# Carrying the late keys' sums in the log domain in a stick-breaking attention layer

## The chip, the cores and the metric

The kernel is one launch on one core of a Trainium2 chip. It holds a whole decoder of twelve layers: the residual `x` (8 batches of 256 tokens, 128 wide, float32) stays in SBUF while one layer after the other runs. The metric is the device time of the core in microseconds. The engines are named as the profile names them: PE is TensorE (PEld are its weight loads), ACT is ScalarE, DVE is VectorE, POOL is GpSimd.

## The reference, cut to what matters

The change touches one layer, the second attention layer (`L1_attn`), which uses stick-breaking weights in place of a softmax:

```python
def _sb_attention(x, Wq, Wk, Wv, Wo):              # NUM_HEADS = 16, d = 8
    q, k, v = ...                                  # (b, h, n, d) from x @ W.T
    logits = jnp.einsum('bhid,bhjd->bhij', q, k) * scale
    mask = jnp.triu(jnp.ones((n, n), dtype=bool), 0)
    log_z = jnp.where(mask, jnp.float32(-100000.0), jax.nn.log_sigmoid(logits))
    log_beta = jnp.where(mask, jnp.float32(0.0), jax.nn.log_sigmoid(-logits))
    total = jnp.sum(log_beta, axis=-1, keepdims=True)
    re_cum_log_beta = total - jnp.cumsum(log_beta, axis=-1)
    att = jnp.exp(log_z + re_cum_log_beta)
    o = jnp.einsum('bhij,bhjd->bhid', att, v)
    rem = 1.0 - jnp.sum(att, axis=-1)
    o = o + rem[..., None] * v
    o = o.transpose(0, 2, 1, 3).reshape(b, n, e)
    return o @ Wo.T
```

So the weight of query i on key j < i is exp(logit - the sum of softplus(logit) over the keys j, j+1, ..., i-1). What is left to 1 goes to the query's own value.

## The kernel before, in words

`stick_heads` (L1255) computes this layer for 8 batches. The 256 keys are cut into 128 early and 128 late ones. Keys stand on partitions, and queries of several heads stand beside each other on the free axis. A step works on two PSUM banks of 128x512 (`psL`, called a = 0 and 1). A batch has 6 steps in two halves of eight heads. The first step of a half (kk = 0) holds the late keys against the late queries, of four heads in each bank. The other two (kk = 1, 2) hold the early keys against all 256 queries, of two heads in each bank.

The way of one step s through the engines:

- PE, `logits(s)` (L1404 or L1407, then the mask by L1411 or L1415) fills the banks with the logits.
- DVE, `clamp(s)` (L1623) copies them, cut at 40, into `soft`, a ring of three steps.
- ACT, `soften(s)` (L1556, L1559) takes exp and ln(1 + ...) in place.
- DVE, `settle(s)` (L1628) takes the maximum with the logits, which completes the softplus.
- PE, `remains(s)` (L1422) multiplies by `neg_tri`, a lower triangle of -1, and adds to the banks: the sums over the keys of the same block of 128.
- ACT (L1585) takes exp into `probs`.
- PE, `weigh(b, r)` (L1439 for early keys, L1443 for late keys) multiplies with the values, whose slots also hold a column of ones, into the bank `psO`.

The factor that the late keys put on the weights of the early ones for late queries is not in these exponentials. The kernel keeps two partial results, `raw` (early keys) and `late` (late keys) (`keep_raw`, L1550 and L1551 on ACT, once per half), spreads the sums of weights of both over the value rows (`spread_sums`, L1453 and L1454 on PE), and puts them together afterwards. DVE makes `left` (L1636) and `rest` (L1638). POOL makes yT = raw - rest (L1329), left = left * yT (L1332) and yT = late - left (L1334) for the late queries. PE projects (L1462) and DVE adds to `x` and takes the next layer's statistics (L1644 to L1650).

Nothing is planned at run time: each engine runs its list in program order, and semaphores hold it. On PE the loop at L1487 issues `remains(s)`, `logits(s + 2)`, and then a share of the other work that depends on the place p of the step in its batch (L1492 to L1515): queries and `weigh(b - 1, 2)` at p = 0, values and `weigh(b - 1, 3)` at p = 1, `spread_sums(b - 1)` at p = 2, `weigh(b, 0)` at p = 3, `weigh(b, 1)` and `project(b - 1)` at p = 4, a transpose of the next input at p = 5. ACT runs `soften(s + 1)` and then the exponentials of step s (L1574), DVE `settle(s + 1)` and then `clamp(s + 2)` (L1662).

After the last step the chain is serial: exponentials, `weigh(7, 2)`, `weigh(7, 3)`, `keep_raw`, `spread_sums(7)`, `weigh_rest(7)`, POOL, `project(7)`, `settle_x(7)`. Then the next layer (`L1x`, `lone_head`) starts.

## Time and profile before

| | us |
|---|---|
| Median of 3 runs | 1724.22 (1717.46, 1724.22, 1724.46) |
| The profiled execution, its own time | 1717.46 |
| Its span in the profile | 1715.7 |
| PE busy over the span | 1318.8 (77%) |
| ACT, DVE, POOL busy | 918.6, 949.8, 412.0 |
| `stick_heads`, first logits to the last addition to `x` | 452.3 to 683.7 |

The profiled execution was the lowest of the three. The busy share is a mean over twelve layers with different limits, so it says little about this change. What counts is the stretch from 452 to 684 us in which `stick_heads` runs. A PE matmul record in a timeline row is `start, duration, engine, line, operation, out<-in, rows*columns of weights, shape of the moving operand, count`. The weights come from one operand and the data that stream past them from the other. One f32 matmul of the code leaves two records (and two weight loads), one bf16 matmul leaves one.

### The profile page before, as it was taken

Reading aid. Unit: us, or ns where it says so; the run is one execution under the profiler, and the core shown is the slowest. Engines: PE = TensorE matmul, PEld = TensorE weight load, DVE = VectorE, ACT = ScalarE, POOL = GpSimd, SP = SyncE. Lnnn points to the kernel's source line nnn. Section 1 sums busy time; section 2 is a strip of 40 time slices with the busy share of each in tenths; the row PEclk is TensorE's granted clock in tenths of the full one; section 3 lists DMA queues with packets and bytes.
Section 4 is the critical chain, followed back from the end, with each engine's and each line's share of the span. In section 5 each row is a group of like instructions: output and inputs, shape, how many; then the busy total and the mean of one; then the engine's idle time right before and its main releaser. Section 6 shows DMA issues by size and latency. Waiting matters only on the chain. (4 is left out here: it accounts for less than half of the span.)

```text
span 1715.7 us, 27748 instructions
## 1 busy us (share of the span) xinstructions
PE 1318.8 (77%) x9025; PEld 805.2 (47%) x9025; DVE 949.8 (55%) x3716; ACT 918.6 (54%) x2209; POOL 412.0 (24%) x505
## 2 busy tenths in 40 slices
PE   5888888877899998959987877774182677887574
PEld 3455555544444443544564554463162544444464
DVE  4577777764366665553123766656123666666432
ACT  2678888762387775623412766642020476766232
POOL 5433333210312221100004332003353042210134
PEclk9889999998999999968997998985595889989687
DMA  7900000000000000000005000000222000000012
GB/s 212 140 2 2 2 2 1 2 1 1 1 1 1 1 1 1 1 1 1 1 1 181 1 2 1 2 1 22 67 58 77 13 8 13 14 8 1 10 58 79
DMA packets 60262, 42.32 MB, mean 25 GB/s; under 512 B 13188, under 2 KB 54120, under 8 KB 60120
## 3 DMA queue, kind: packets, MB, share of 16 engines
q1 hardware_dynamic: 54752, 32.42, 8.0%
q0 software_dynamic: 3552, 7.33, 1.3%
q8 instruction: 74, 1.21, 0.3%
q10 hardware_dynamic: 1816, 0.81, 0.2%
q14 instruction: 68, 0.56, 0.1%
HBM read 25.88 MB, written 14.66 MB: 24 GB/s over the span
## 5 line engine op out<-in xcount | busy, mean ns | idle before, releaser
L791 ACT ACTIVATE L0a_e<-L0a_e,L0a_neg_max 128x256 f32<-128x256 f32 (+1 forms) x512 | 190.6, 447 | 19.6 <-DVE L0a_neg_max L867 19.6
L678 PE MATMUL L0a_psE<-ident,L0a_e 128*128 128x128 f32 x768 | 119.4, 284 | 16.8 <-DVE L0a_probs L876 8.1
L1215 DVE CUSTOM_DVE_ANT_0 L3x_e<-L3x_psS,L3x_mask_rows 128x256 f32<-128x256 f32 x256 | 92.9, 420 | 64.5 <-PE L3x_psS L1075 64.5
L678 PEld LDWEIGHTS L0a_psE<-ident,L0a_e 128*128 128x128 f32 x768 | 85.7, 143 | 72.5 <-issue 38.4
L1163 ACT ACTIVATE L3x_e<-L3x_e,L3x_neg_max 128x256 f32<-128x256 f32 x256 | 110.7, 502 | 11.9 <-DVE L3x_neg_max L1215 11.9
L791 ACT ACTIVATE L2a_e<-L2a_e,L2a_neg_max 128x128 f32<-128x128 f32 (+1 forms) x256 | 95.2, 445 | 32.7 <-DVE L2a_neg_max L867 32.7
L1083 PE MATMUL L3x_psE<-ident,L3x_e 128*128 128x128 f32 x512 | 80.8, 289 | 28.9 <-DVE scores_L_experts_L L1225 14.5
L567 POOL TENSOR_SCALAR L0a_km<-L0a_kT,quad_rows 128x256 f32<-128x256 f32 x64 | 57.9, 922 | 158.3 <-ACT L0a_kT L784 158.3
L867 DVE CUSTOM_DVE_ANT_0 L2a_e<-L2a_psS,causal_rows 128x128 f32<-128x128 f32 (+1 forms) x256 | 75.9, 352 | 35.6 <-PE L2a_psS L668 30.2
L867 DVE CUSTOM_DVE_ANT_0 L0a_e<-L0a_psS,trinity 128x128 f32<-128x128 f32 (+1 forms) x256 | 75.2, 353 | 35.7 <-PE L0a_psS L668 31.7
L867 DVE CUSTOM_DVE_ANT_0 L0a_e<-L0a_psS,causal_rows 128x128 f32<-128x128 f32 (+1 forms) x256 | 75.3, 353 | 34.7 <-PE L0a_psS L668 31.1
L1422 PE MATMUL L1a_psL<-L1a_soft,neg_tri 128*128 128x512 f32 x192 | 92.9, 606 | 0.9 <-DVE L1a_soft L1628 0.9
L1083 PEld LDWEIGHTS L3x_psE<-ident,L3x_e 128*128 128x128 f32 x512 | 57.3, 145 | 71.9 <-ACT L3x_e L1163 53.5
L1628 DVE TENSOR_TENSOR L1a_soft<-L1a_soft,L1a_psL 128x512 f32<-128x512 f32 x96 | 61.7, 684 | 50.2 <-ACT L1a_soft L1559 50.0
L799 ACT COPY L0a_probs<-L0a_psE 128x512 f32<-128x512 f32 x96 | 55.2, 575 | 44.0 <-PE L0a_psE L678 43.8
L876 DVE COPY L0a_probs<-L0a_psE 128x512 f32<-128x512 f32 x96 | 66.0, 688 | 8.5 <-PE L0a_psE L678 7.7
L678 PE MATMUL L2a_psE<-ident,L2a_e 128*128 128x128 f32 x384 | 63.3, 300 | 9.0 <-DVE L2a_probs L876 5.6
L1623 DVE TENSOR_SCALAR L1a_soft<-L1a_psL 128x512 f32<-128x512 f32 x96 | 61.6, 684 | 12.7 <-PE L1a_psL L1411 8.9
L692 PE MATMUL L0a_psO<-L0a_probs,L0a_v 128*32 128x256 f32 x512 | 46.3, 437 | 27.8 <-DVE x_resid L889 27.8
L1556 ACT ACTIVATE L1a_soft<-L1a_soft 128x512 f32<-128x512 f32 x96 | 57.4, 633 | 13.0 <-DVE L1a_soft L1623 12.9
L678 PEld LDWEIGHTS L2a_psE<-ident,L2a_e 128*128 128x128 f32 x384 | 47.5, 153 | 31.9 <-ACT L2a_e L791 21.5
L1171 ACT COPY scores_L_experts_L<-L3x_psE 128x512 f32<-128x512 f32 x64 | 36.6, 572 | 42.1 <-PE L3x_psE L1083 42.1
(649 smaller groups left out, 3111.2 us busy)
## 6 DMA issues: line engine op xcount, KB each, us to landing
L2f_rows<-packed_rows SPq DMA_DIRECT2D x8, 325.0 KB
packed_rows<-zeros SPq DMA_DIRECT2D x1, 2560.0 KB, 30.5
experts_L_L<-in_L_ffn_w_dram SPq DMA_DIRECT2D x1, 2048.0 KB, 8.2
unpacked_rows<-zeros SPq DMA_DIRECT2D x1, 2048.0 KB, 20.0
scores_L_experts_L<-in_L_ffn_w_dram SPq DMA_DIRECT2D x1, 2048.0 KB, 8.2
L2f_back_rows<-unpacked_rows SPq DMA_DIRECT2D x16, 128.0 KB, 2.6
L3x_mask_rows<-in_mask_Bx1xSxS_ff_dram SPq DMA_DIRECT2D x8, 256.0 KB, 2.7
sorted_rows<-zeros SPq DMA_DIRECT2D x1, 1472.0 KB, 19.0
```

Source lines behind the costliest of these rows:

```text
L567: last = nc.gpsimd.tensor_scalar(km[:, b % 3, j, :], kT[:, b % 3, :], w["rows4"][:, j:j + 1], None, ALU.mult)
L678: last = nc.tensor.transpose(psE[i % 2][:, c * P:(c + 1) * P], e[:, i % RING, c * P:(c + 1) * P], mem.ident[:])
L791: last = nc.scalar.activation(at, at, ACT.Exp, bias=neg[:, i % RING, j:j + 1], scale=-1.0)
L867: last = nc.vector.tensor_tensor_reduce(out=e[:, i % RING, at], in0=psS[r][:, at], in1=hidden, scale=-scale, scalar=MOST, op0=ALU.add, op1 ...
L876: nc.vector.tensor_copy(kept_at(i), turned_exp(i)).then_inc(s_kept_dve, 1)
L1083: last = nc.tensor.transpose(psE[i % 2][:, c * P:(c + 1) * P], e[:, i % RING, c * P:(c + 1) * P], mem.ident[:])
L1163: last = nc.scalar.activation(at, at, ACT.Exp, bias=neg[:, i % RING, j:j + 1], scale=-1.0)
L1215: last = nc.vector.tensor_tensor_reduce(out=e[:, i % RING, j * S:(j + 1) * S], in0=psS[r][:, j * S:(j + 1) * S], in1=mrow[:, b % 2, t, :], ...
L1422: nc.tensor.matmul(bank(s, a)[:], w["neg_tri"][:], soft(s, a), start=False, stop=True, skip_group_check=True).then_inc(s_acc, 1)
L1556: nc.scalar.activation(soft(s, a), soft(s, a), ACT.Exp).then_inc(s_exp, 1)
L1623: nc.vector.tensor_scalar(soft(s, a), bank(s, a)[:], 40.0, None, ALU.min).then_inc(s_min, 1)
L1628: nc.vector.tensor_tensor(soft(s, a), soft(s, a), bank(s, a)[:], ALU.max).then_inc(s_soft, 1)
```

## The change

The sum over the late keys now enters the early keys' banks before the exponential, so no part has to be put together afterwards.

- A matrix `neg_ones` (128x128, all -1) is built by POOL at the start of the kernel, one memset between existing ones.
- `remains(s)` at kk > 0 issues a second matmul for each bank: `neg_ones` times the softplus of the late keys of the same two heads (256 columns) is added to the columns of the late queries. The order becomes neg_tri and neg_ones for a = 0, then both for a = 1.
- `soft` becomes two tiles: `soft_far` (late keys, kept for the whole half, one per half) and `soft_near` (early keys, two slots). The waits of `clamp` follow.
- `weigh(b, r)` now does, for four heads of each half of `psO` (r = 2 * half + odd), first the early and then the late keys into the same columns, 8 matmuls per r as before. It waits for the exponentials of bank a = odd only.
- `late`, `left` and what makes them go away: the copy L1551, the matmul L1454, DVE's L1636, POOL's L1332 and L1334. `keep_raw` runs once per batch and copies 512 columns at once.

```diff
         def soft(s, a):
-            return softs[:, s % 3, a, :]
+            b, half, kk = place(s)
+            return far[:, half, a, :] if kk == 0 else near[:, kk - 1, a, :]
...
-                    nc.gpsimd.tensor_tensor(yT[:], raw[:], rest[:], ALU.subtract).then_inc(shares, 1)
-                    pool.wait_ge(s_left, b + 1)
-                    pool.wait_ge(shares, 2 * b + 1)
-                    nc.gpsimd.tensor_tensor(left[:], left[:], yT[:, :, P:S], ALU.mult).then_inc(shares, 1)
-                    pool.wait_ge(shares, 2 * b + 2)
-                    nc.gpsimd.tensor_tensor(yT[:, :, P:S], late[:], left[:], ALU.subtract).then_inc(s_yT, 1)
+                    nc.gpsimd.tensor_tensor(yT[:], raw[:], rest[:], ALU.subtract).then_inc(s_yT, 1)
...
                 def remains(s):
+                    b, half, kk = place(s)
                     for a in range(2):
                         pe.wait_ge(s_soft, 2 * s + a + 1)
-                        nc.tensor.matmul(bank(s, a)[:], w["neg_tri"][:], soft(s, a), start=False, stop=True,
-                                         skip_group_check=True).then_inc(s_acc, 1)
+                        last = nc.tensor.matmul(bank(s, a)[:], w["neg_tri"][:], soft(s, a), start=False, stop=kk == 0, skip_group_check=True)
+                        if kk > 0:
+                            at = bank(s, a)[:].rearrange("p (a q) -> p a q", a=2)
+                            later = far[:, half, a, (2 * kk - 2) * P:2 * kk * P].rearrange("p (a q) -> p a q", a=2)
+                            last = nc.tensor.matmul(at[:, :, P:S], w["neg_ones"][:], later, start=False, stop=True, skip_group_check=True)
+                        last.then_inc(s_acc, 1)
 
                 def weigh(b, r):
-                    half, t = divmod(r, 2)
-                    if t == 0:
-                        pe.wait_ge(s_prob, 2 * (STEPS * b + HALF_STEPS * half + 3))
-                        pe.wait_ge(s_v, b + 1)
-                        if half == 1:
-                            pe.wait_ge(s_raw, 2 * b + 1)
-                        elif b >= 1:
-                            pe.wait_ge(s_left, b)
-                    for odd in range(2):
+                    half, odd = divmod(r, 2)
+                    pe.wait_ge(s_prob, 2 * (STEPS * b + HALF_STEPS * half + 2) + odd + 1)
+                    pe.wait_ge(s_v, b + 1)
+                    if r == 0 and b >= 1:
+                        pe.wait_ge(s_raw, b)
+                    for t in range(TPB):
                         for j in range(4):
...
                 def spread_sums(b):
-                    pe.wait_ge(s_raw, 2 * b + 2)
+                    pe.wait_ge(s_raw, b + 1)
...
-                    nc.tensor.matmul(psO[:, 0:2 * P], w["spread"][:], late[:], start=True, stop=True).then_inc(s_late, 1)
...
-                def keep_raw(b, half):
-                    act.wait_ge(s_pv, 4 * b + 2 * half + 2)
+                def keep_raw(b):
+                    act.wait_ge(s_pv, 4 * (b + 1))
...
-                    nc.scalar.copy(raw[:, half, :], psO[:, 0:S])
-                    nc.scalar.copy(late[:, half, :], psO[:, S:S + P]).then_inc(s_raw, 1)
+                    nc.scalar.copy(raw[:], O).then_inc(s_raw, 1)
...
-                    if p == 4:
-                        keep_raw(b, 0)
...
-                    dve.wait_ge(s_late, b + 1)
-                    nc.vector.tensor_scalar(left[:], psO[:, 0:2 * P].rearrange("p (a q) -> p a q", a=2), 1.0, None,
-                                            ALU.subtract).then_inc(s_left, 1)
```

PE in the middle of the layer, at p = 2 of a batch (the step that also spreads the sums), before; `soft` is the softplus, `qm` the queries, `kT` the keys:

```order
L1422 MATMUL L1a_psL<-L1a_soft,neg_tri 128x512 x2
L1407 MATMUL L1a_psL<-L1a_qm,L1a_kT 128x512 x2
L1415 MATMUL L1a_psL<-strict,identb 128x2x128 x2
L1453 MATMUL L1a_psM<-L1a_raw,spread_sums 128x512
L1454 MATMUL L1a_psO<-L1a_raw_late,spread_sums 128x256
```

The same place with the change:

```order
L1418 MATMUL L1a_psL<-L1a_soft_near,neg_tri 128x512
L1422 MATMUL L1a_psL<-L1a_soft_far,neg_ones 128x2x128
L1418 MATMUL L1a_psL<-L1a_soft_near,neg_tri 128x512
L1422 MATMUL L1a_psL<-L1a_soft_far,neg_ones 128x2x128
L1402 MATMUL L1a_psL<-L1a_qm,L1a_kT 128x512 x2
L1410 MATMUL L1a_psL<-strict,identb 128x2x128 x2
L1451 MATMUL L1a_psM<-L1a_raw,spread_sums 128x512
```

Two matmuls of 256 columns came in behind the two triangles, and one of 256 columns at the end of the step went away.

PE at the end of the layer, after the last logits, before:

```order
L1422 MATMUL L1a_psL<-L1a_soft,neg_tri 128x512 x2
L1439 MATMUL L1a_psO<-scores_L_experts_L,L1a_v 32x256 x8
L1443 MATMUL L1a_psO<-scores_L_experts_L,L1a_v 32x128 x8
L1453 MATMUL L1a_psM<-L1a_raw,spread_sums 128x512
L1454 MATMUL L1a_psO<-L1a_raw_late,spread_sums 128x256
L1462 MATMUL L1a_psM<-L1a_wo_rows,L1a_yT 128x128 x4
```

The same place with the change:

```order
L1418 MATMUL L1a_psL<-L1a_soft_near,neg_tri 128x512
L1422 MATMUL L1a_psL<-L1a_soft_far,neg_ones 128x2x128
L1418 MATMUL L1a_psL<-L1a_soft_near,neg_tri 128x512
L1422 MATMUL L1a_psL<-L1a_soft_far,neg_ones 128x2x128
L1436 MATMUL L1a_psO<-scores_L_experts_L,L1a_v 32x256 x4
L1440 MATMUL L1a_psO<-scores_L_experts_L,L1a_v 32x128 x4
L1436 MATMUL L1a_psO<-scores_L_experts_L,L1a_v 32x256 x4
L1440 MATMUL L1a_psO<-scores_L_experts_L,L1a_v 32x128 x4
L1451 MATMUL L1a_psM<-L1a_raw,spread_sums 128x512
L1459 MATMUL L1a_psM<-L1a_wo_rows,L1a_yT 128x128 x4
```

The 16 value matmuls are the same in number and width, but stand in two groups by bank a, and the second spreading matmul is gone.

## Rows read from the trace of the kernel before

**Rows 1.** The instructions on the tile psL: duration min/median/max in ns, first and last start
```profile
L1404 PE MATMUL L1a_psL<-L1a_qm,L1a_kT x64: 587/640/692, 452.3 to 656.9; 32*128 32x512 f32 x64
```

**Rows 2.** Busy time by stretch: from:to length, busy us of each engine, granted clock, DMA
```profile
475.00:670.00 195.00, 195.00 (x1066) 82.03 (x1067) 130.06 (x234) 155.36 (x315) 37.28 (x41) 1.00 0.00 1
```

**Rows 3.** Groups by line, 475 to 660 us, PE: busy us, mean ns, idle before
```profile
L1422 PE MATMUL L1a_psL<-L1a_soft,neg_tri 128*128 128x512 f32 x168 | 81.4, 607 | 0.7 <-DVE L1a_soft L1628 0.7
L1454 PE MATMUL L1a_psO<-L1a_raw_late,spread_sums 128*128 128x256 f32 x12 | 3.6, 379 | 0.0
```

**Rows 4.** The same view of ACT
```profile
L1556 ACT ACTIVATE L1a_soft<-L1a_soft 128x512 f32<-128x512 f32 x84 | 50.3, 633 | 10.8 <-DVE L1a_soft L1623 10.7
L1559 ACT ACTIVATE L1a_soft<-L1a_soft 128x512 f32<-128x512 f32 x82 | 46.7, 621 | 0.0
L1585 ACT ACTIVATE scores_L_experts_L<-L1a_psL 128x512 f32<-128x512 f32 x84 | 45.2, 594 | 0.0
L1550 ACT COPY L1a_raw<-L1a_psO 128x256 f32<-128x256 f32 x14 | 5.2, 372 | 15.7 <-PE L1a_psO L1443 15.7
```

**Rows 5.** Timeline of PE inside the layer: start us, duration us, then the instruction
```profile
546.22 0.59 PE L1374 MATMUL L1a_psM<-L1a_hT,wT_L_attn_Wk 128*128 128x256 f32 x2
546.74 1.07 PE L1439 MATMUL L1a_psO<-scores_L_experts_L,L1a_v 128*32 128x256 f32 x16
547.74 1.98 PE L1422 MATMUL L1a_psL<-L1a_soft,neg_tri 128*128 128x512 f32 x4
...
555.48 1.02 PE L1453 MATMUL L1a_psM<-L1a_raw,spread_sums 128*128 128x512 f32 x2
556.34 0.59 PE L1454 MATMUL L1a_psO<-L1a_raw_late,spread_sums 128*128 128x256 f32 x2
556.77 1.88 PE L1422 MATMUL L1a_psL<-L1a_soft,neg_tri 128*128 128x512 f32 x4
...
565.91 1.16 PE L1462 MATMUL L1a_psM<-L1a_wo_rows,L1a_yT 128*128 128x128 f32 x8
566.90 1.88 PE L1422 MATMUL L1a_psL<-L1a_soft,neg_tri 128*128 128x512 f32 x4
```

**Rows 6.** Timeline of PE at the start of the layer
```profile
467.09 1.98 PE L1422 MATMUL L1a_psL<-L1a_soft,neg_tri 128*128 128x512 f32 x4 [0.19 <-DVE L1a_soft L1628]
...
474.93 1.98 PE L1422 MATMUL L1a_psL<-L1a_soft,neg_tri 128*128 128x512 f32 x4 [0.67 <-DVE L1a_soft L1628]
```

**Rows 7.** Timeline of all engines at the end of the layer
```profile
670.69 1.88 PE L1422 MATMUL L1a_psL<-L1a_soft,neg_tri 128*128 128x512 f32 x4
...
673.26 1.07 PE L1439 MATMUL L1a_psO<-scores_L_experts_L,L1a_v 128*32 128x256 f32 x16 [0.69 <-ACT scores_L_experts_L L1585]
...
675.43 1.12 PE L1453 MATMUL L1a_psM<-L1a_raw,spread_sums 128*128 128x512 f32 x2 [0.66 <-ACT L1a_raw_late L1551]
...
677.12 0.42 DVE L1636 TENSOR_SCALAR L1a_left<-L1a_psO 128x256 f32<-128x256 f32 x1 [5.00 <-PE L1a_psO L1454]
677.47 0.68 DVE L1638 SCALAR_TENSOR_TENSOR L1a_rest<-L1a_psM,L1a_vT 128x512 f32<-128x512 f32 x1
678.23 1.26 POOL L1329 TENSOR_TENSOR L1a_yT<-L1a_raw,L1a_rest 128x512 f32<-128x512 f32 x1 [10.85 <-DVE L1a_rest L1638]
679.63 0.72 POOL L1332 TENSOR_TENSOR L1a_left<-L1a_left,L1a_yT 128x256 f32<-128x256 f32 x1
...
681.21 2.08 PE L1462 MATMUL L1a_psM<-L1a_wo_rows,L1a_yT 128*128 128x128 f32 x8 [4.22 <-POOL L1a_yT L1334]
683.32 0.42 DVE L1644 TENSOR_TENSOR x_resid<-x_resid,L1a_psM 128x256 f32<-128x256 f32 x1 [5.17 <-PE L1a_psM L1462]
```

**Rows 8.** Busy time by stretch around the layer's end
```profile
676.00:680.00 4.00, 0.98 (x4) 0.34 (x2) 1.02 (x2) 0.00 (x0) 1.63 (x2) 1.00 0.00 0
...
682.00:694.00 12.00, 7.00 (x21) 3.98 (x19) 3.93 (x11) 4.93 (x9) 2.52 (x3) 0.50 0.00 0
```

**Rows 9.** Timeline of POOL behind the constants at the kernel's start
```profile
30.72 0.61 POOL L548 TENSOR_TENSOR L0a_h<-x_resid,mean_var 128x256 f32<-128x256 f32 x1 [9.41 <-ACT rstd L762]
```

More of the change, by code:

```diff
@@ L288, in _ @@
                                                    base=HD - 1, pattern=[[HD, H]], channel_multiplier=-1))
+                steps.step(nc.gpsimd.memset(w["neg_ones"][:], -1.0))
                 steps.step(nc.gpsimd.memset(w["neg_tri"][:], -1.0))
@@ L1276, in stick_heads @@
         v, vT = sb("v", [P, 3, TPB * H * SLOT]), sb("vT", [P, 3, 2, S])
-        softs = sb("soft", [P, 3, 2, 512])
+        far, near = sb("soft_far", [P, 2, 2, 512]), sb("soft_near", [P, 2, 2, 512])
         probs = probs_at.rearrange("p (f a k n) -> p f a k n", f=2, a=2, k=3)
-        raw, late, rest, yT = sb("raw", [P, 2, S]), sb("raw_late", [P, 2, P]), sb("rest", [P, 2, S]), sb("yT", [P, 2, S])
-        left = sb("left", [P, 2, P])
+        raw, rest, yT = sb("raw", [P, 2, S]), sb("rest", [P, 2, S]), sb("yT", [P, 2, S])
         wo_rows, wv_nat, wv_rows = sb("wo_rows", [P, 2, P]), sb("wv_nat", [P, P]), sb("wv_rows", [P, 2, P])
@@ L1283, in stick_heads @@
         psO, psM = ps("psO"), ps("psM")
+        O = psO[:].rearrange("p (a q) -> p a q", a=2)
         scales, consts = sem("scales"), sem("consts")
@@ L1291, in stick_heads @@
         s_acc, s_prob, s_pv = sem("log_filled"), sem("probs_ready"), sem("pv_done")
[L1292 to L1295 removed]
+        s_raw, s_den, s_rest, s_yT, s_out, s_x = (sem("raw_ready"), sem("sums_spread"), sem("rest_ready"), sem("yT_ready"),
+                                                  sem("out_done"), sem("x_done"))
         chain = sem("dve_chain")
@@ L1435, in weigh @@
+                def weigh(b, r):
+                    half, odd = divmod(r, 2)
[4 more added lines that the diff above has]
+                    for t in range(TPB):
                         for j in range(4):
-                            at = (t * H + 8 * half + 4 * odd + j) * SLOT - 16 * odd
+                            at = (t * H + 4 * r + j) * SLOT - 16 * odd
@@ L1437, in weigh @@
                             rows = slice(32 * j, 32 * j + 32)
                             if t == 0:
-                                last = nc.tensor.matmul(psO[rows, 0:S], v[:, b % 3, at:at + 32],
-                                                        probs[:, half, odd, j // 2, (j % 2) * S:(j % 2) * S + S],
-                                                        start=odd == 0, stop=odd == 1, skip_group_check=True)
-                            else:
-                                last = nc.tensor.matmul(psO[rows, S:S + P], v[:, b % 3, at:at + 32], probs[:, half, odd, 2, j * P:(j + 1) * P],
-                                                        start=odd == 0, stop=odd == 1, skip_group_check=True)
+                                nc.tensor.matmul(O[rows, half, :], v[:, b % 3, at:at + 32],
+                                                 probs[:, half, odd, j // 2, (j % 2) * S:(j % 2) * S + S],
+                                                 start=odd == 0, stop=False, skip_group_check=True)
+                            else:
+                                last = nc.tensor.matmul(O[rows, half, P:S], v[:, b % 3, at:at + 32],
+                                                        probs[:, half, odd, 2, j * P:(j + 1) * P],
+                                                        start=False, stop=odd == 1, skip_group_check=True)
@@ L1583, in _ @@
                         if b >= 1:
-                            act.wait_ge(s_pv, 4 * (b - 1) + 2 * half + (2 if kk == 0 else 1))
+                            act.wait_ge(s_pv, 4 * (b - 1) + 2 * half + a + 1)
                         nc.scalar.activation(probs[:, half, a, (kk + 2) % 3, :], bank(s, a)[:], ACT.Exp).then_inc(s_prob, 1)
                     if p == 1 and b > 0:
-                        keep_raw(b - 1, 1)
-                    if p == 4:
-                        keep_raw(b, 0)
+                        keep_raw(b - 1)
                     if p == 3 and b + 2 < B:
@@ L1593, in _ @@
                         keep_h(b + 3)
-                keep_raw(B - 1, 1)
+                keep_raw(B - 1)
             @block.vector
@@ L1618, in clamp @@
                 def clamp(s):
+                    b, half, kk = place(s)
                     for a in range(2):
                         dve.wait_ge(s_z, 2 * s + a + 1)
-                        if s >= 3:
+                        if kk == 0 and b >= 1:
+                            dve.wait_ge(s_acc, 2 * (s - STEPS + 2) + a + 1)
+                        if kk > 0 and s >= 3:
                             dve.wait_ge(s_acc, 2 * (s - 3) + a + 1)
@@ L3187, in decoder @@
         w["place"], w["spread"] = sb("place_rows", [P, 2, P]), sb("spread_sums", [P, P])
-        w["neg_tri"], w["ones"], w["earlier"] = (sb(n, [P, P]) for n in ("neg_tri", "ones", "earlier"))
+        w["neg_tri"], w["neg_ones"], w["ones"], w["earlier"] = (sb(n, [P, P]) for n in ("neg_tri", "neg_ones", "ones", "earlier"))
         w["count"], w["count_int"] = sb("count_from_one", [P, GN]), sb("count_int", [P, GN], I32)
```

4 lines of the change are left out of this document (removed).

## The prediction
> **What bounds the kernel now.** I first looked for the stretch that the change can touch, with the view of one tile (`psL` of this layer): `stick_heads` runs from its first logits at 452.3 us [rows 1] to the addition to `x` at 683.3 us [rows 7]. Then I read the busy times by stretch inside it. From 475 to 670 us PE is busy for 195.00 of 195.00 us at a granted clock of 1.00, while ACT has 155.36 and DVE 130.06 [rows 2]. A busy PE is not yet a bound PE, since the ends of matmuls are modelled and overlap the next start. So the third view was the groups by line, for the idle time before each. PE's 168 records of the triangle waited 0.7 us in all for DVE's softplus [rows 3], and no other PE group of that view between 475 and 660 us has idle time. The other engines do wait: ACT 10.7 us for the clamp and 15.7 us for the value matmuls [rows 4]. The fourth view, the timeline of PE, has to settle it by starts alone. A spreading matmul of 512 columns starts at 555.48, the one of 256 columns at 556.34, the next triangle at 556.77 [rows 5]. That is 0.86 and 0.43 us, exactly in the ratio of the columns, so there are no stalls hidden in the durations. PE streams columns without a pause through the middle of this layer, and what is added there is paid in full. At the layer's end it is otherwise: from about 671 to 683 us each engine waits for another [rows 7].
>
> **The price of one added matmul.** The new matmul is f32, 128x128 weights, 256 columns moving. The kernel before has that form: L1454, 0.43 us from start to start for its two records (556.34 to 556.77) [rows 5]. Its recorded mean of 379 ns a record [rows 3] holds the drain, which overlaps, and is not the price. From above, L1374 is the same form in front of weights of another shape: 546.22 to 546.74, 0.52 us [rows 5]. From below nothing in a saturated PE makes it cheaper than its columns, so 0.427 (half of the 512 pair, 0.86, rounded down) is the low end. I take 0.43: the neighbours of the new matmul are 128x128 f32 weights on both sides for three of four, as at L1454. The output columns lie in two runs of 128 instead of one, and the mask matmul L1415 already writes in this way.
>
> The Trainium skill's page "TensorE: Matmul & The Clock Gate", section "Back-to-back issue gap", says that in a stream of load and matmul pairs the spacing is set by both, and that narrow matmuls are spaced wider than their columns. That rule speaks against the change, as it trades no wide matmul for narrow ones. The trace agrees only at 128 columns: the eight records of the projection take 0.99 us (565.91 to 566.90), 0.124 each where a quarter of 0.43 would be 0.107 [rows 5]. At 256 columns the pair is at its column price. With the same absolute surplus of 17 ns on each of the 128 new records the sum would be 2.2 us higher.
>
> **The sum in the saturated part.**
> - Added: two banks at four of six steps of a batch, 8 per batch, 64 in all: 64 x 0.43 = +27.5 us.
> - Removed: L1454 for batches 0 to 6, 7 x 0.43 = -3.0 us. The eighth is in the tail below.
> - `weigh`: 8 matmuls of 256 and 8 of 128 columns per half, as before. The first took 1.00 us (546.74 to 547.74) [rows 5]. Moved to other groups, they keep their sum: 0, with 0.1 us a group either way (32 groups) as bound, 3 us. The waits for the exponentials of one bank instead of two are earlier, never later.
> - The layer's start: PE still waits for the softplus there, 0.19 us at 467.09 and 0.67 us at 474.93 [rows 6]. The matmuls added to steps 1 and 2 (4 x 0.43 = 1.7 us) run partly into these waits. DVE's `clamp(3)` stands behind a copy of the values which PE now delivers later, so not all is hidden: -1.0, between 0 and -1.7.
> - ACT loses the copy L1551 and every second L1550 (0.37), DVE loses `left` (0.42), POOL two operations (L1332 took 0.72) [rows 4, 7]. In the middle these engines have slack, so 0 each. ACT had to wait 15.7 us in 14 `keep_raw` calls [rows 4]. Half of these calls go: that gives ACT slack, and nothing to the end.
> - The new waits. The ring of three becomes `far` and `near`. `clamp` of a late-key step waits for `remains` four steps back, the others for three steps back as before, and `clamp` runs two steps ahead of it: met in any case. The `neg_ones` matmul reads `far` from one or two steps earlier, in order on PE: no wait. Behind the longer `remains(s)` stands `logits(s + 2)`, and behind that DVE and ACT. They get each step 0.86 us later but have 0.86 us more for it.
> - POOL's memset of 128x128 comes ahead of a 9.41 us wait of POOL, which hides it whatever it takes up to that: 0 [rows 9]. If that cover were gone it would cost less than the 1.26 us that POOL takes for four times as many columns of two inputs [rows 7].
>
> Together +27.5 - 3.0 - 1.0 = +23.5 us.
>
> **The tail.** Here the chain from the last triangle (670.69) to the addition to `x` (683.32) is serial, 12.63 us [rows 7]. I rebuild it with T as the start of the last `remains`.
> - Bank 0 gets its triangle and ones by T + 1.45 and its exponential (0.59) [rows 4] runs until about T + 2.1. Bank 1 is complete at T + 2.73 (1.88 and two times 0.43), its exponential ends at T + 3.35.
> - `weigh(7, 2)` needs only the first exponential and runs from T + 2.6, beside the second. Then `weigh(7, 3)` alone, about 0.95 with the drain: T + 4.4. Before, all 32 records stood behind both exponentials (from 673.26).
> - One copy of 512 columns, at the 0.59 of ACT's exponentials of that width [rows 4], in place of two that overlap: T + 5.05.
> - The spreading matmul, 1.12 [rows 7]: T + 6.2. No second one.
> - `rest`, 0.68, straight behind it: T + 7.0. Before, it stood behind the second matmul and `left` (677.12, 677.47).
> - POOL, 1.26, once: T + 8.35. Before, two more of 0.72 with their gaps until 681.2.
> - The projection. Before, it took 2.08 us at 681.21, because the granted clock had fallen: 1.00 from 676 to 680, then 0.50 from 682 on, which is 1.2 GHz [rows 8]. PE had had nothing to do since the spreading matmul's end near 677. At full clock the same eight records took 1.16 [rows 5]. Now the gap is T + 6.2 to T + 8.4, 2.2 us, where 3 us still passed at full clock before. I take the full clock: T + 9.6.
>
> So 9.6 instead of 12.6. The 0.86 of the last step's added matmuls is inside these 9.6 and already in the +27.5, so the tail's own term is -3.9 (-2.8 if the clock falls all the same).
>
> **The sum.** +23.5 - 3.9 = +19.6 us. Against the profiled execution's own time, 1717.46, that is 1737. But that execution was the lowest of three, and 6.8 us under their median of 1724.22. Such a spread is not in the change, so I add to the median: 1743.8, and I say 1743.
>
> **The rivals.**
> - *The weights' loads show* (the first bound above): each added matmul costs 0.52 in place of 0.43, 64 x 0.09 = +5.8 us: 1749. For it: with four loads of 128x128 f32 in a row the load engine has less room. Against it: L1454 and its neighbour are just such a row.
> - *The clock stays up past the layer's end.* From 682 to 694 us PE runs at 0.50 with 7.00 us busy [rows 8]. If the shorter tail kept 2.4 GHz through the next layer's start, up to half of that, 3.5 us, would go: 1740. Against it: between the projection and the next layer's transposes PE has another gap of about 5 us, which is longer than the one in which the clock fell.
> - *ACT, not PE, sets the steps* (the other side). A step costs ACT about 3.4 us of its own (50.3, 46.7 and 45.2 us over 42, 41 and 42 steps) [rows 4], where PE has 4.4 us on average (185 us for the 42 steps in the same rows' stretch) and less in the short steps. Were PE paced by it, the added matmuls would fill gaps and only the tail's gain be left: 1724.2 - 3.9 = 1720, faster. It decides once more than 20 of the 23.5 us fall into waits of PE. Against it: ACT is idle for a fifth of the time and PE's waits in the middle are 0.7 us.
> - *Half hidden*: as the last, but only in PE's short steps (the eight at p = 5, and the six other kk > 0 steps of the last two batches, which have no projections of inputs beside them): 14 x 0.86 = 12 us hidden, 1732. Against it stands the same row.
>
> **How the numbers follow.** The forecast holds with 0.68, the loads with 0.12, the clock with 0.08, half hidden with 0.07, ACT with 0.05. The first three give 1740 to 1749. With the spread between runs (the median of three may fall on the low level, 6.8 us lower) the range that holds 8 in 10 is 1732 to 1752. 0.5% (about what a measurement can tell) is 8.6 us: slower needs more than 1732.8. Slower 0.88, within 0.5% 0.07, faster 0.05.
>
> **What would show it.** In the profile after: PE busy 100% from 475 to about 690 us, and the distance between a step's first triangle and the next logits at 1.92 us for kk = 0, 2.8 for kk > 0. The ones' pair 0.43 apart from its follower. PE's idle time before the triangle still about 1 us. The layer from first logits (452.3) to the addition to `x` (683.3) 19 to 20 us longer: about 250.6 instead of 231.0. In the tail, the projection at about 1.2 us, 2.2 us behind the spreading matmul. It would be wrong if PE shows waits before `remains` of many microseconds and the layer has grown by less than 12 us, or if other stages move by more than a microsecond or two.

## The result, and the profile after

The changed kernel takes 1747.47 us as a median (1746.98 to 1747.76), the kernel before 1721.03 us (1717.46 to 1724.46) with one more execution beside the three told of above. The ratio is 1.0153 with a 95% interval of 1.0126 to 1.0181, so it is slower by 1.5%. The profiled execution of the changed kernel took 1735.4 us with a span of 1733.7 us, 18.0 us over the span before. It lies 12 us under the four executions of the median, so the profile shows a faster execution than the median does, and its stretches outside the layer are not those of the median.

The first view again is the busy time by stretch inside the layer, then the groups of PE by line (busy us, mean ns of one, idle time before):

```profile
475.00:690.00 215.00, 215.00 (x1165) 101.26 (x1164) 126.60 (x224) 154.13 (x291) 27.04 (x27) 1.00 0.00 1
...
L1418 PE MATMUL L1a_psL<-L1a_soft_near,neg_tri 128*128 128x512 f32 x112 | 59.5, 613 | 0.0
L1422 PE MATMUL L1a_psL<-L1a_soft_far,neg_ones 128*128 128x256 f32 x112 | 33.3, 379 | 0.0
```

They answer to [rows 2] and [rows 3]. PE is still busy without a break at a clock of 1.00, now until 690 us, and from 475 us on it has no idle time before its triangle or its ones. ACT's busy time is 154.13 us in 215 us, where it was 155.36 in 195: the other engines did not get more work, they got more time. A timeline of PE at p = 4 of a batch (start us, duration us) shows the new pairs behind a group of `weigh`:

```profile
567.85 0.64 PE L1436 MATMUL L1a_psO<-scores_L_experts_L,L1a_v 128*32 128x256 f32 x8
568.31 0.40 PE L1440 MATMUL L1a_psO<-scores_L_experts_L,L1a_v 128*32 128x128 f32 x8
568.64 1.12 PE L1418 MATMUL L1a_psL<-L1a_soft_near,neg_tri 128*128 128x512 f32 x2
569.60 0.59 PE L1422 MATMUL L1a_psL<-L1a_soft_far,neg_ones 128*128 128x256 f32 x2
570.03 1.02 PE L1418 MATMUL L1a_psL<-L1a_soft_near,neg_tri 128*128 128x512 f32 x2
570.89 0.59 PE L1422 MATMUL L1a_psL<-L1a_soft_far,neg_ones 128*128 128x256 f32 x2
571.41 1.13 PE L1399 MATMUL L1a_psL<-L1a_qm,L1a_kT 32*128 32x512 f32 x4
```

The first pair of ones takes 0.43 us (569.60 to 570.03), as L1454 did. The second takes 0.52 (570.89 to 571.41), as L1374 did in front of weights of 32 rows. That 0.09 is not new: in the kernel before, the triangle stood in that place and paid it. From the first triangle to the next logits the step takes 2.77 us (568.64 to 571.41). Before, a step whose triangles also stood behind `weigh` took 1.92 (547.74 [rows 5] to this row):

```profile
549.66 1.13 PE L1404 MATMUL L1a_psL<-L1a_qm,L1a_kT 32*128 32x512 f32 x4
```

The difference of 0.85 is twice 0.43 within the rounding of the starts.

The layer can be measured in every profile by two starts, that of its first logits and that of its last addition to `x`: 452.3 and 683.3 before, 231.0 us, and 449.5 and 701.1 after, 251.6 us. So it is 20.6 us longer. The tail of the changed kernel answers to [rows 7]:

```profile
690.66 1.02 PE L1418 MATMUL L1a_psL<-L1a_soft_near,neg_tri 128*128 128x512 f32 x2
...
693.33 0.64 PE L1436 MATMUL L1a_psO<-scores_L_experts_L,L1a_v 128*32 128x256 f32 x8
...
694.09 0.64 PE L1436 MATMUL L1a_psO<-scores_L_experts_L,L1a_v 128*32 128x256 f32 x8
...
695.01 0.58 ACT L1547 COPY L1a_raw<-L1a_psO 128x512 f32<-128x512 f32 x1 [0.98 <-PE L1a_psO L1440]
...
695.65 1.13 PE L1451 MATMUL L1a_psM<-L1a_raw,spread_sums 128*128 128x512 f32 x2 [0.70 <-ACT L1a_raw L1547]
696.87 0.69 DVE L1632 SCALAR_TENSOR_TENSOR L1a_rest<-L1a_psM,L1a_vT 128x512 f32<-128x512 f32 x1 [4.79 <-issue]
697.64 1.26 POOL L1329 TENSOR_TENSOR L1a_yT<-L1a_raw,L1a_rest 128x512 f32<-128x512 f32 x1 [13.05 <-DVE L1a_rest L1632]
...
698.96 2.08 PE L1459 MATMUL L1a_psM<-L1a_wo_rows,L1a_yT 128*128 128x128 f32 x8 [2.18 <-POOL L1a_yT L1329]
701.07 0.42 DVE L1638 TENSOR_TENSOR x_resid<-x_resid,L1a_psM 128x256 f32<-128x256 f32 x1 [3.51 <-PE L1a_psM L1459]
```

From 690.66 to 701.07 it is 10.41 us against 12.63, although 0.86 us of matmuls were added in it. The projection follows the spreading matmul after only 2.18 us of idle PE, and still took 2.08 us. The granted clock goes with it (same columns as [rows 8]):

```profile
696.00:698.00 2.00, 0.78 (x2) 0.00 (x0) 0.69 (x1) 0.00 (x0) 0.36 (x1) 0.99 0.00 0
698.00:700.00 2.00, 1.04 (x5) 1.04 (x6) 0.00 (x0) 0.00 (x0) 0.90 (x1) 0.50 0.00 0
```

It fell at 698, about 1.2 us after the spreading matmul had ended, to the lower of its two levels, 1.2 GHz.

Two questions were open after this. Is the price of the ones really PE's columns and nothing else? And why are the medians 26.4 us apart, when the layer is 20.6 us longer?

### The profile page after: what moved, and what is told of

It is laid out like the page before. It is cut to its first block and busy times, and to the rows that moved or that the text cites. A ratio compares the mean times of both kernels' runs of the same rounds, so it can differ in the third digit from the quotient of the medians.

```text
span 1733.7 us, 27918 instructions
## 1 busy us (share of the span) xinstructions
PE 1339.4 (77%) x9137; PEld 827.9 (48%) x9137; DVE 946.9 (55%) x3708; ACT 918.7 (53%) x2185; POOL 400.3 (23%) x490
## 5 line engine op out<-in xcount | busy, mean ns | idle before, releaser
L679 PE MATMUL L0a_psE<-ident,L0a_e 128*128 128x128 f32 x768 | 121.9, 288 | 16.8 <-DVE L0a_probs L877 8.2
L679 PE MATMUL L2a_psE<-ident,L2a_e 128*128 128x128 f32 x384 | 64.9, 305 | 9.1 <-DVE L2a_probs L877 5.7
L1418 PE MATMUL L1a_psL<-L1a_soft_near,neg_tri 128*128 128x512 f32 x128 | 67.9, 612 | 0.2 <-DVE L1a_soft_near L1625 0.2
L693 PE MATMUL L0a_psO<-L0a_probs,L0a_v 128*32 128x256 f32 x512 | 43.3, 411 | 27.8 <-DVE x_resid L890 27.8
L1625 DVE TENSOR_TENSOR L1a_soft_near<-L1a_soft_near,L1a_psL 128x512 f32<-128x512 f32 x64 | 41.1, 684 | 41.4 <-ACT L1a_soft_near L1555 41.4
L1581 ACT ACTIVATE scores_L_experts_L<-L1a_psL 128x512 f32<-128x512 f32 x96 | 53.5, 594 | 12.8 <-PE L1a_psL L1422 12.8
L1322 POOL TENSOR_SCALAR L1a_qm<-L1a_qT,quad_rows 128x256 f32<-128x256 f32 x32 | 29.0, 923 | 112.2 <-ACT L1a_qT L1536 112.2
## 6 DMA issues: line engine op xcount, KB each, us to landing
sorted_rows<-zeros SPq DMA_DIRECT2D x1, 1472.0 KB, 19.7
```

What stands on the lines that cost most here:

```text
L679: last = nc.tensor.transpose(psE[i % 2][:, c * P:(c + 1) * P], e[:, i % RING, c * P:(c + 1) * P], mem.ident[:])
L693: nc.tensor.matmul(O[rows, half, :], v[:, b % 3, at:at + 32], probs[:, r, j, 0:S], start=odd == 0, stop=False, skip_group_check=True)
L1418: last = nc.tensor.matmul(bank(s, a)[:], w["neg_tri"][:], soft(s, a), start=False, stop=kk == 0, skip_group_check=True)
L1581: nc.scalar.activation(probs[:, half, a, (kk + 2) % 3, :], bank(s, a)[:], ACT.Exp).then_inc(s_prob, 1)
```

## The experiments

The table gathers the twelve runs and the two kernels. `warm(n)` issues n bf16 matmuls of 512 columns on a free bank, whose result nothing reads; "nine warm" in the table is `warm(9)`, and what "before, warm tail" and "six warm" hold is told at their place. "Time" is the median less the median of the kernel before, both from the same chip. "Layer" is its length in the profile, "grown" that less 231.0. "Seventh layer" is the time from the first matmul on the tile psS of the second `quad_heads` layer (L2a), some 200 us behind the change, to the first of the layer after it.

| kernel | median us | time | layer | grown | time less grown | seventh layer |
|---|---|---|---|---|---|---|
| before | | 0 | 231.0 | 0 | 0 | 218.8 |
| before, again | 1720.07 | -0.4 | 231.0 | 0.0 | -0.4 | 218.4 |
| before + 64 zero matmuls | 1741.83 | +26.8 | 257.7 | +26.7 | +0.1 | 217.2 |
| before + 8 zero matmuls | 1723.22 | +3.2 | 234.5 | +3.5 | -0.3 | 218.6 |
| before, warm tail | 1723.15 | +2.7 | 230.2 | -0.8 | +3.5 | 218.2 |
| changed | 1747.47 | +26.4 | 251.6 | +20.6 | +5.8 | 221.9 |
| changed, again | 1742.05 | +27.0 | 251.6 | +20.6 | +6.4 | 221.8 |
| changed, third | 1747.78 | +27.8 | 251.5 | +20.5 | +7.3 | 221.8 |
| changed + 8 zero matmuls | 1749.13 | +29.1 | 255.0 | +24.0 | +5.1 | 221.8 |
| changed + 64 zero matmuls | 1767.95 | +47.5 | 278.3 | +47.3 | +0.2 | 221.9 |
| changed, without ones | 1716.26 | +1.2 | 224.1 | -6.9 | +8.1 | 222.0 |
| changed, nine warm | 1735.41 | +20.4 | 250.6 | +19.6 | +0.8 | 218.2 |
| changed, nine and six warm | 1740.71 | +20.3 | 250.7 | +19.7 | +0.6 | 218.2 |
| changed, ones in bf16 | 1719.76 | -0.3 | 230.7 | -0.3 | 0.0 | 218.7 |

Where ten or more executions were made, they mostly spread over some 12 us (the kernel before over 1707 to 1720 on one chip, 1712 to 1725 on another; with the warm tail over 19), so the column "time" is good to about 2 to 5 us. "Layer" is taken from one trace and repeats to 0.1 us, except that the last projection takes 2.08 us in some profiles and 1.16 in others, which is told of below.

**The ones taken away.** The diff, against the changed kernel:

```diff
-                        if kk > 0:
-                            at = bank(s, a)[:].rearrange("p (a q) -> p a q", a=2)
-                            later = far[:, half, a, (2 * kk - 2) * P:2 * kk * P].rearrange("p (a q) -> p a q", a=2)
-                            last = nc.tensor.matmul(at[:, :, P:S], w["neg_ones"][:], later, start=False, stop=True, skip_group_check=True)
```

> The changed kernel without the 64 neg_ones matmuls, so that the late keys' factor is left out of the early keys' weights; all else of the change stays. Theory 1 (PE is bound by its columns, 0.427 us per added matmul): the layer is 251.6 - 27.3 = 224.3 us, which is 6.7 us shorter than the kernel before, and the time is 25 to 28 us under the changed kernel. Theory 3 (ACT at 3.4 us a step would have paced part of the steps): the layer gets shorter by less than 22 us, and PE shows waits for ACT or DVE.

Measured: the layer is 224.1 us, 27.5 under the changed kernel. But 0.9 of that is no price of the ones: the last projection took 1.16 us here and 2.08 in the changed kernel. The other 26.6 are 0.42 for each of the 64. The time is 25.8 us under that of the changed kernel on the same chip (1716.26 against 1742.05), and against the kernel before the ratio is 1.0008 (0.999 to 1.0026). PE is still the bound, with 0.7 us of idle time in 185 us:

```profile
475.00:660.00 185.00, 184.33 (x1004) 76.75 (x1002) 121.40 (x218) 148.52 (x283) 25.75 (x26) 1.00 0.00 1
...
L1418 PE MATMUL L1a_psL<-L1a_soft_far,neg_tri 128*128 128x512 f32 x56 | 26.4, 594 | 0.7 <-DVE L1a_soft_far L1621 0.7
```

So ACT does not pace the steps, not even in a layer 27 us shorter, and theory 3 falls. The rest of the change is worth 6.9 us in the layer (231.0 to 224.1), or 6.0 without the faster projection.

**The same matmuls put into the kernel before.** The weights are a tile of zeros, so the result stays:

```diff
+                        if kk > 0:
+                            at = bank(s, a)[:].rearrange("p (a q) -> p a q", a=2)
+                            some = soft(s, a)[:, 0:S].rearrange("p (a q) -> p a q", a=2)
+                            last = nc.tensor.matmul(at[:, :, P:S], w["zeros"][:], some, start=False, stop=True, skip_group_check=True)
```

> The kernel before with 64 more matmuls at the same places, of the same form (128x128 f32 weights, 256 columns), with a matrix of zeros as weights, so nothing else of the change is there. Theory 1: the layer grows from 231.0 by 64 x 0.427 = 27.3 less about 1 hidden at the start and up to 1 at the end, to 256 to 258 us, and the time by 25 to 28 us. Rival (loads show): by 64 x 0.52 = 33 us. Rival (hidden): by less than 15 us.

Measured: 257.7 us, 26.7 more than before, and +26.8 us in time (ratio 1.0156, 1.0124 to 1.0187). That is 64 x 0.427 less 0.6, and the last projection took 2.08 us in both. The two steps agree: from this kernel to the changed one, both with a projection of 2.08 us, the layer loses 6.1 us, and from before to the one without ones 6.0 with the projection taken out.

**The cost doubled.** In the changed kernel a matmul of zeros goes ahead of each one of ones:

```diff
+                            nc.tensor.matmul(at[:, :, P:S], w["zeros"][:], later, start=False, stop=False, skip_group_check=True)
                             last = nc.tensor.matmul(at[:, :, P:S], w["neg_ones"][:], later, start=False, stop=True, skip_group_check=True)
```

> The changed kernel with each neg_ones matmul preceded by one of the same form with zeros as weights, so the suspected cost is doubled and the result unchanged. Theory 1 (columns on a saturated PE): the layer 251.6 + 64 x 0.427 = 278.9 us. If loads show for four narrow pairs in a row: 282 or more.

Measured: 278.3 us, 26.7 more again, or 27.6 (0.43 each) when the 0.9 us of a projection at 1.16 us here are taken out. The timeline of PE shows the narrow pairs, now two in a row (four records, each with its load of 128x128 f32), and their pitch:

```profile
579.27 0.59 PE L1422 MATMUL L1a_psL<-L1a_soft_far,zeros 128*128 128x256 f32 x2
579.70 0.59 PE L1423 MATMUL L1a_psL<-L1a_soft_far,neg_ones 128*128 128x256 f32 x2
580.13 1.02 PE L1418 MATMUL L1a_psL<-L1a_soft_near,neg_tri 128*128 128x512 f32 x2
580.99 0.59 PE L1422 MATMUL L1a_psL<-L1a_soft_far,zeros 128*128 128x256 f32 x2
581.42 0.59 PE L1423 MATMUL L1a_psL<-L1a_soft_far,neg_ones 128*128 128x256 f32 x2
```

0.43 from each to the next (579.27, 579.70, 580.13): the loads do not show at 256 columns, and that rival falls.

**The ones in bf16.** Price by columns also means price by type. DVE writes a bf16 copy of the late keys' softplus, and the matrix is bf16:

```diff
+                    if s % HALF_STEPS == 0:
+                        b, half, kk = place(s)
+                        for a in range(2):
+                            dve.wait_ge(s_soft, 2 * s + a + 1)
+                            nc.vector.tensor_copy(far16[:, half, a, :], far[:, half, a, :]).then_inc(s_far, 1)
...
+                            pe.wait_ge(s_far, 4 * b + 2 * half + a + 1)
-                            later = far[:, half, a, (2 * kk - 2) * P:2 * kk * P].rearrange("p (a q) -> p a q", a=2)
+                            later = far16[:, half, a, (2 * kk - 2) * P:2 * kk * P].rearrange("p (a q) -> p a q", a=2)
```

> The changed kernel with its neg_ones matmuls in bf16: the matrix is bf16, and DVE writes a bf16 copy of the late keys' softplus behind settle of each late-key step (4 more DVE operations per batch). Theory 1 (price is PE time by columns and type; a bf16 matmul of 256 columns takes 0.11 us by the mask matmuls): the layer 224.1 + 64 x 0.11 = 231 us, about as before the change, and the time 0 to 8 us over the kernel before. If DVE's added work (0.7 us each, 32 in all) were on the path: up to 20 us more than that. Sums that small keys share are rounded to bf16, so the result moves by a little.

Measured: the layer 230.7 us, the time 0.3 us under the kernel before (ratio 1.0005, 0.9987 to 1.0022). PE's timeline:

```profile
570.74 1.02 PE L1419 MATMUL L1a_psL<-L1a_soft_near,neg_tri 128*128 128x512 f32 x2
571.60 0.27 PE L1424 MATMUL L1a_psL<-L1a_soft_far,neg_ones 128*128 128x256 bf16 x1
571.71 1.02 PE L1419 MATMUL L1a_psL<-L1a_soft_near,neg_tri 128*128 128x512 f32 x2
```

One record instead of two and 0.11 us instead of 0.43. The 32 copies of DVE are hidden. So this version of the change costs nothing and gains nothing that these runs can tell: the 6.0 us that the rest of the change saves, and 0.9 of a projection that took 1.16 us in this profile, pay for 64 x 0.11 = 7.0. It rounds the softplus of the late keys to bf16 before it is summed.

**The gap ahead of the last projection.** Nine bf16 matmuls on a free bank fill it:

```diff
                 spread_sums(B - 1)
+                warm(9)
                 project(B - 1)
```

> The changed kernel with nine bf16 matmuls of 512 columns on a free bank between the last spreading matmul and the last projection, where PE has 2.2 us of nothing. Theory A (the granted clock fell because of that gap): it stays at 1.00, the last projection takes 1.2 us in place of 2.08 and the layer is 250.6 us. Theory B (it falls for what PE did before the gap, since the last steps): the projection takes 2.08 us all the same, or starts later, and the layer is 251.6 us or more.

Measured: the layer 250.6 us, 1.0 less. PE's timeline and the clock:

```profile
696.59 2.11 PE L1344 MATMUL L1a_psL<-identb 128*128 128x512 bf16 x9
698.94 1.16 PE L1459 MATMUL L1a_psM<-L1a_wo_rows,L1a_yT 128*128 128x128 f32 x8 [0.24 <-POOL L1a_yT L1329]
...
690.00:700.00 10.00, 9.05 (x67) 4.95 (x65) 1.85 (x6) 1.78 (x3) 1.26 (x1) 1.00 0.01 2
```

The clock stays at 1.00 and the projection takes 1.16 us, as theory A has it. One profile would not show that, since with the gap left open the projection also took 1.16 us in three of seven kernels (below). Two more with the gap filled, in the next pair of runs, give 1.16 as well. But the time fell by 6.6 us (1735.41 against 1742.05 on the same chip), and only 1.0 of that is in the layer. The seventh layer has 218.2 us here and 221.8 in the changed kernel on the same chip, which is another 3.6; the last 2 us are within the spread of the executions.

**Warm on both sides.** Six more `warm` behind the last projection of the changed kernel, and in the kernel before 18 ahead of it and six behind:

> The changed kernel with the nine bf16 matmuls ahead of the last projection and six more behind it. With nine, the layer was 250.6 us and the projection 1.16 us, and the time 6.6 us lower, of which only 1.0 lies in the layer. Theory C (the rest comes from the granted clock in later layers, which depends on when this layer ends): no fixed relation, the rest of the program anywhere between 1482 and 1490 us. Theory D (a warm tail helps the next layer directly): the next layer's first matmuls run at 1.00 and the time is at or below that with nine.

> The kernel before with 18 bf16 matmuls of 512 columns in the gap of 4.2 us ahead of the last projection and six behind it. If the clock falls for the gap, the projection takes 1.2 us in place of 2.08 and the layer 230.0 us; the next layer may start at 1.00, which would be worth up to 3 us more. Expected 1 to 4 us faster than the kernel before, if drift in other layers does not cover it. This is the candidate for a kernel faster than both.

The changed kernel gains nothing from the six (250.7 us in the layer, +20.3 in time). In the kernel before the projection also drops to 1.16 us and the layer to 230.2, but the time does not follow: ratio 1.0003 (0.998 to 1.0027). Its profile shows that the next layer took 63.5 us instead of 58.4 from its first transpose to the first of the layer behind it, with a clock of 0.80 from 700 to 716 us, which had 1.00 before. So this candidate does not beat the kernel before, and theory D falls. No version here beats both kernels.

**Where the other 6 us are.** Three sets of runs of unaltered kernels:

> The changed kernel once more, unaltered, to see its level between runs. Theory 1 (the layer is longer by 20.5 us as its profile shows, and what the medians show beyond that, 26.4 against 20.5, is drift of the granted clock in other layers between executions): the layer in the profile again 251.6 us from the first logits to the last addition to x, while the whole time wanders between about 1735 and 1748, and the difference in other layers goes with the mean granted clock. Theory 2 (the matmuls cost more in ordinary runs than in the profiled one): the layer itself varies, 252 to 258 us.

> The kernel before once more, as a kernel of its own, to see how far two sets of executions of one program lie apart. Both theories: the layer 231.0 us, the ratio to the kernel before 1.000 within 0.2%. Everything outside the layer took 1484 us in the profiled executions of the kernel before and of the one with zero weights, 1482 to 1490 in those of the changed kernel; if that is drift from execution to execution, the same spread shows here.

> The changed kernel, unaltered, a third time. It was 26.4 and 27.0 us over the kernel before by medians where its layer is 20.6 us longer; the kernels with the warm tail were 20.4 and 20.3 over at 19.6 and 19.7 in the layer. Theory C1 (a fixed property of this program: its later layers run longer at a lower granted clock): again 26 to 27 us over, and the seventh layer (the one 200 us after the change) 221.9 us in the profile where the kernel before has 218.6. Theory C2 (chance between executions): the surplus is anywhere between 18 and 28.

The kernel before against itself is 0.9998 (0.998 to 1.0016). The changed kernel is +27.0 (ratio 1.0159, 1.0133 to 1.0185) and +27.8 (1.0158, 1.0139 to 1.0177). The layer is 251.6, 251.6 and 251.5 us in its three profiles, so theory 2 falls: it does not vary. The surplus of 5.8 to 7.3 us repeats too, in three sets of 4 to 6 executions. The intervals of the three ratios begin at about 22, 23 and 24 us, all above the 20.6 of the layer. So it is more than chance between executions, but it does not lie in the layer. About half of it is visible in the seventh layer, 218.4 to 218.8 us in the two profiles of the kernel before and 221.8 to 221.9 in the three of the changed one. The stretch from 60 to 80 us into that layer, before and after, has the same instructions to run:

```profile
963.80:983.80 20.00, 15.28 (x154) 10.41 (x154) 14.87 (x75) 13.91 (x37) 7.44 (x9) 1.00 0.00 1
```

```profile
981.60:1001.60 20.00, 15.16 (x133) 9.65 (x133) 13.01 (x69) 11.78 (x32) 7.53 (x9) 0.83 0.01 2
```

PE gets 154 records done in the kernel before and 133 in the changed one, in the same 20 us, and the granted clock is 0.83 instead of 1.00: 6.8 us at half speed, by which 3.4 us would be lost, and the layer is 3.1 longer. In the two kernels with nine warm matmuls 200 us earlier it is not there. Last, the layer's end was moved by 3.4 us without touching its tail, in both kernels, with zero matmuls in batch 3 alone:

```diff
+                        if s // STEPS == 3 and kk > 0:
+                            some = soft(s, a)[:, 0:S].rearrange("p (a q) -> p a q", a=2)
+                            last = nc.tensor.matmul(..., w["zeros"][:], some, start=False, stop=True, skip_group_check=True)
```

> The changed kernel with eight more matmuls of zeros (256 columns f32) in batch 3 only, so that the layer ends 3.4 us later and nothing else differs. The layer 251.6 + 3.4 = 255.0 us by every theory. Theory C1 (the surplus of about 6 us over the layer's growth belongs to the changed tail): 26.5 + 3.4 = 30 us over the kernel before. Theory C3 (it hangs on when the layer ends, against a clock that falls and rises in later layers): the surplus over the layer's growth is another one, as with 64 more matmuls, where the time was 47.5 over and the layer 47.3.

> The kernel before with the same eight matmuls of zeros in batch 3, nothing else. The layer 231.0 + 3.4 = 234.4 us by every theory. Theory C1: 3.4 us over the kernel before. Theory C3: 3.4 plus a surplus between -4 and +8 us, which no change in the layer explains.

Measured: layers of 255.0 and 234.5 us, times +29.1 and +3.2. The surplus stays with the changed kernel (5.1) and away from the kernel before (-0.3), as C1 has it. But C1 does not hold for all kernels with the changed tail. The one with ones in bf16 has that tail and neither the surplus nor the slow seventh layer, and the one with doubled ones has the slow seventh layer and a time with no surplus. A single shift, by 3.4 us, does not rule out C3 either. Nor does all of the clock repeat with the program, as the first layer shows, which runs ahead of the edited one. Measured like the seventh, it took 360.9 us in one profile of the kernel before and 358.0 in the other. The same 6.7 us, 60 us into it, in these two profiles:

```profile
93.60:100.30 6.70, 6.34 (x46) 2.92 (x47) 2.59 (x13) 3.63 (x11) 0.00 (x0) 0.50 0.00 1
93.60:100.30 6.70, 6.53 (x90) 4.21 (x91) 4.65 (x24) 4.11 (x12) 0.00 (x0) 1.00 0.01 4
```

The three profiles of the changed kernel have 358.0, 360.9 and 360.9 us there. The last attention layer (L3x) also varies within one program: 221.4 and 224.0 us before, 220.5, 221.9 and 224.2 with the change. So the clock's falls in some layers change from execution to execution, by 3 to 4 us, and in the seventh layer the extra low stretch was in all three profiles of the changed kernel and in neither of the kernel before. What in the edits decides the seventh layer stays open. The 2 to 4 us of the surplus that are not in it were not found: they are no more than what one execution differs from another in those other layers, and only one execution in each set can be looked into.

## Why the prediction was right or wrong, point by point

- *PE bounds the middle.* Right. PE is busy for 215.00 of 215.00 us with 64 matmuls more, and 184.33 of 185 with none of them.
- *The price, 0.43 us.* Right: the pairs stand 0.43 apart, and the layer grew by 0.42 to 0.43 for each matmul in the three comparisons once the projection's 0.9 us are taken out. The rival with 0.52 each was wrong. The rule of the Trainium skill's page "TensorE: Matmul & The Clock Gate" ("Back-to-back issue gap") on loads and matmuls setting the pitch together is not seen at 256 columns of f32, even with four loads in a row. The prediction saw it at 128 columns, with 0.124 us for each of the projection's eight records, and that was a mean over unlike ones: the first starts at 565.91 and the second at 566.12, and the other six follow at 0.11. So even there the pitch is 5 ns over the columns' price of 0.107, but for 0.1 us once behind weights of 32 columns. The estimate of +2.2 us had no ground in the trace.
- *`weigh` keeps its sum.* Right. A group of 16 records took 0.79 us (567.85 to 568.64), and two of them are the two old forms, 1.00 and 0.57.
- *The start hides 1.0 us.* Right within 0.15: from the first logits to the triangle of step 3 the time grew from 22.6 (474.93 - 452.3) to 23.5 us, where 1.7 us had been added. PE's wait of 0.67 us before that triangle is gone. To the last triangle it grew by 22.8 (690.66 - 449.5 against 670.69 - 452.3), where 62 x 0.43 - 3.0 - 1.0 = 22.7 was worked out.
- *The tail, step by step.* With T = 690.66 the second group of `weigh` starts at T + 3.4, the spreading matmul at T + 5.0, `rest` at T + 6.2, the projection at T + 8.3, each within 0.15 us of the working. Then it missed.
- *The projection at full clock.* This is the step that failed. It was taken at 1.16 us because 3 us had passed at full clock in the kernel before and the new gap is 2.2. It took 2.08, the clock having fallen 1.2 us into the gap, and the layer is 20.6 us longer instead of 19.6. The inference from one fall was too strong: the time from PE's last matmul to the fall is not fixed. In the four profiles with the gap of 4.22 us it was 3.3 to 4.2 us, in four with the gap of 2.18 us it was 1.2 to 1.5, and it differs between profiles of one program (1.2, 1.5 and 1.5 in the three of the changed kernel). The seven kernels with this tail and the same gap of 2.18 us split: 2.08 us for the projection in four (changed, again, third, with 8 zero matmuls) and 1.16 us in three (without ones, doubled ones, bf16). In these three the clock fell about 2 us after the projection's start. Each of the three was profiled once, so whether the kernel or the execution decides it is not shown. The row of the one without ones, and its clock from the spreading matmul's end on:

```profile
676.76 1.16 PE L1455 MATMUL L1a_psM<-L1a_wo_rows,L1a_yT 128*128 128x128 f32 x8 [2.18 <-POOL L1a_yT L1329]
...
674.60:678.70 4.10, 1.16 (x8) 0.97 (x8) 1.40 (x4) 0.00 (x0) 1.26 (x1) 1.00 0.00 0
678.80:680.50 1.70, 0.00 (x0) 0.00 (x0) 0.35 (x3) 0.00 (x0) 0.00 (x0) 0.50 0.00 0
```

- *The clock stays up past the layer's end.* It did not. From 700 to 712 us PE ran at 0.52 with 6.66 us busy, where the kernel before had 0.50 and 7.00 from 682 to 694 [rows 8], and the next layer took 58.4 us in both. The reason given against this rival was misread, though: PE is idle for 2.42 us behind the projection in the kernel before, not for about 5, since a small matmul of the next layer starts at 685.71.

```profile
700.00:712.00 12.00, 6.66 (x19) 3.74 (x19) 3.93 (x11) 4.93 (x9) 2.52 (x3) 0.52 0.00 1
...
685.71 0.76 PE L1841 MATMUL L1x_psV<-bias_rows,ones_row 1*128 1x128 f32 x2 [2.42 <-PEq L92]
```

- *The other layers stand still.* Wrong, and by the largest amount. The text said that they would move by no more than a microsecond or two. The seventh moved by 3.1 us, and by 3.0 to 3.5 between any two profiles of the two kernels. The first moved by -3.0 (360.9 to 357.9), but that is no effect of the change, as the kernel before had both lengths. In the medians the surplus was 5.8 us; in the two profiles compared first it was -2.6, 18.0 less 20.6.
- *The sum.* 1743 forecast, 1747.5 measured: +1.0 from the projection, and a surplus of 5.8 outside the layer, less about 3 since 1721.0 is the median of the kernel before once a fourth execution is added. The range of 1732 to 1752 held it because it had room for the spread between executions, not because that surplus had been seen. That the total came within 5 us of 1743 is in part luck: the base fell by 3 while two steps missed upwards.
- *The other side.* ACT at 3.4 us a step did not pace PE, and nothing was half hidden: PE's 215.00 of 215.00 and 184.33 of 185.00 us decide it.

## What to carry to other kernels

When PE's starts in the timeline are spaced exactly by their columns, the engine is saturated, and the cost of an added matmul can be read from a neighbour of the same shape and type by the distance between starts; here that held to 0.01 us each for 64, 128 and 8 of them. A reformulation that saves work at the tail and a little on the saturated engine (6 us here) and pays for it on the saturated one (27 us) loses, and its type is the first thing to change: bf16 made the same matmuls four times cheaper. Compare the stage that was changed, and only then the total: of a surplus of some 6 us here, 3 were seen as a lower granted clock in a layer that no edit had touched, and the same program differs from execution to execution by 3 to 4 us in single layers.

## What the runs showed of the hardware that was not expected

- The granted clock's falls repeat in one layer and not in others. In the six profiles with a seventh layer of 221.8 to 222.0 us (changed, again, third, without ones, doubled, with 8 zero matmuls) and in the eight with 217.2 to 218.8 us, the extra low stretch is there or not, and the two profiles of the kernel before agree, as do the three of the changed one. The two kernels with nine matmuls inserted 200 us earlier do not have it. The seventh layer's instructions are the same in all fourteen. The first layer, also the same in all, had 358.0 us in one execution and 360.9 in another of one program.
- An idle gap of 2.18 us was followed by a matmul at either clock level, with the same value and spreading matmuls before it. The fall came between 1.2 and 4.2 us after PE's last matmul where it came inside a gap. The four kernels with the gap of 4.22 us that were looked at (before, again, and both with zero matmuls) all had the lower level behind it.
- Keeping the clock up at one place can cost it at another: with 24 warm matmuls the kernel before saved 0.8 us in its layer and took 5.1 us longer in the next one, in the one profile of it. Its time did not change (ratio 1.0003).
